# Window attention on one core: transposing the probabilities in quarters of the array, in banks shared with the values

## What was changed

The transposes of an octet become sixteen float32 matmuls of 49 x 49 by a corner of the identity, each in a quarter of the array. They write to two banks, `tv_ps`; the second of them also holds the values. So the values wait for the copy of earlier transposes, and the transposes wait for the copy of the values. TensorE's step puts the transposes between attention and output matrix. ScalarE normalises an octet in two halves, one before it copies the attended values and one at the end of its step, where the whole octet stood between the attended values and the exponentials. VectorE takes the subtraction of the maximum ahead of the statistics, and the sum and the reciprocal ahead of a residual each. Semaphore counts of the normalised input double.

```diff
-        pt_ps = ps("pt_ps", [P, 512])
-        v_ps = ps("v_ps", [P, 512])
+        tv_ps = ps("tv_ps", [P, 2, 512])
...
@@ VectorE step @@
                 if there(k + SCORE_LEAD, last):
                     maximum(g, k + SCORE_LEAD)
-                if stat is not None:
-                    take_stats(*stat[:3], stat[3])
                 if there(k + SCORE_LEAD, last):
                     below_maximum(g, k + SCORE_LEAD)
+                if stat is not None:
+                    take_stats(*stat[:3], stat[3])
                 if stat is not None:
                     take_stats(*stat[:3], stat[4])
+                if there(k + SCORE_LEAD, last):
+                    total(g, k + SCORE_LEAD)
                 if there(k + OUTPUT_LEAD, last):
                     residual(g, k + OUTPUT_LEAD, 0)
                 if there(k + SCORE_LEAD, last):
-                    total(g, k + SCORE_LEAD)
+                    inverse(g, k + SCORE_LEAD)
                 if there(k + OUTPUT_LEAD, last):
                     residual(g, k + OUTPUT_LEAD, 1)
-                if there(k + SCORE_LEAD, last):
-                    inverse(g, k + SCORE_LEAD)
...
@@ ScalarE @@
-            def normalise(g, n, gn):
+            def normalise(g, n, gn, part):
...
+                w = OW * h + QW * part
+                nc.scalar.activation(xn[j % XN_RING][:, w:w + QW, :].rearrange("p w (i j) -> p w i j", j=WIN),
                                      xs[j % STRIPS][:, :].rearrange("p (i w j) -> p w i j", i=WIN,
-                                                                    j=WIN)[:, OW * h:OW * (h + 1)],
+                                                                    j=WIN)[:, w:w + QW],
                                      ACT.Identity, bias=gn[:, 1:2], scale=gn[:, 0:1]).then_inc(xn_ready, 1)
...
             def copy_probs(g, n):
-                nc.scalar.activation(pt[n % 2][:, :, :],
-                                     pt_ps[:, :].rearrange("p (b t) -> p b t", t=PAD)[:, :, 0:TOK],
+                nc.scalar.activation(pt[n % 2][:, :, :].rearrange("p (d c) t -> p c d t", c=2),
+                                     tv_ps[:, :, :].rearrange("p c (d t) -> p c d t", t=P)[:, :, :, 0:TOK],
                                      ACT.Copy).then_inc(pt_copied, 1)
...
             def step(g, k, last=False, crossing=None):
                     copy_qk(g, k + PROJECT_LEAD)
                     copy_values(g, k + VALUE_LEAD)
+                    normalise(g, k + XN_LEAD, gn_next if ahead else gn, 0)
                     copy_attended(g, k + ATTEND_LEAD)
-                    normalise(g, k + XN_LEAD, gn_next if ahead else gn)
                     exps(g, k + SCORE_LEAD)
                     copy_probs(g, k + TURN_LEAD)
+                    normalise(g, k + XN_LEAD, gn_next if ahead else gn, 1)
...
@@ TensorE @@
-            def transposes(g, n):
+            def transposes(g, n, end):
                 pe.wait_ge(norm_done, RING * g + n + 1)
-                if n > 0:
+                pe.wait_ge(v_copied, RING * g + min(n + VALUE_LEAD - TURN_LEAD + 1, end))
+                if n + VALUE_LEAD - TURN_LEAD >= end:
                     pe.wait_ge(pt_copied, RING * g + n)
+                pe.nop(nofuse=True)
                 for d in range(HALF):
-                    last = nc.tensor.transpose(pt_ps[:, d * P:(d + 1) * P],
-                                               pnorm[n % 2][:, 2 * d:2 * d + 2, :].rearrange("p a t -> p (a t)"),
-                                               id_sb[:, :])
+                    h, e = d // 2, d % 2
+                    for a in range(2):
+                        for c in range(2):
+                            rows = slice(PAD * c, PAD * c + TOK)
+                            last = nc.tensor.matmul(tv_ps[PAD * a:PAD * a + TOK, c, P * d:P * d + TOK],
+                                                    pnorm[n % 2][rows, 4 * h + 2 * e + a, 0:TOK], id_sb[rows, rows],
+                                                    start=True, stop=True)
                 last.then_inc(pt_done, 1)
...
             def values(g, n):
                 if n > 0:
                     pe.wait_ge(v_copied, RING * g + n)
+                if n > VALUE_LEAD - TURN_LEAD:
+                    pe.wait_ge(pt_copied, RING * g + n - (VALUE_LEAD - TURN_LEAD))
...
@@ TensorE step @@
                     attend(g, k + ATTEND_LEAD, end)
+                if there(k + TURN_LEAD, end):
+                    transposes(g, k + TURN_LEAD, end)
                 if there(k + OUTPUT_LEAD, end):
                     output(g, k + OUTPUT_LEAD)
-                if there(k + TURN_LEAD, end):
-                    transposes(g, k + TURN_LEAD)
```

More of the change, by code:

```diff
@@ L184, in w_ps @@
         def w_ps(n):
-            return (sc_ps[:, 0, 0:MID], sc_ps[:, 1, 0:MID], v_ps[:, 0:MID])[n]
+            return (sc_ps[:, 0, 0:MID], sc_ps[:, 1, 0:MID], tv_ps[:, 1, 0:MID])[n]
         def strip_of(g):
@@ L275, in low_part @@
                 if more:
-                    pool.wait_ge(xn_ready, OCTETS * g + n + 2)
+                    pool.wait_ge(xn_ready, 2 * (OCTETS * g + n + 2))
                 pool.wait_ge(xh_ready, OCTETS * g + n + 1)
@@ L307, in _ @@
             pool.wait_ge(pads_ready, PADS)
-            pool.wait_ge(xn_ready, 1)
+            pool.wait_ge(xn_ready, 2)
             high_part(0)
@@ L433, in step @@
                     next(between, None)
-                if stat is not None:
-                    take_stats(*stat[:3], stat[3])
-                    next(between, None)
                 if there(k + SCORE_LEAD, last):
@@ L440, in step @@
                 if stat is not None:
+                    take_stats(*stat[:3], stat[3])
+                    next(between, None)
+                if stat is not None:
                     take_stats(*stat[:3], stat[4])
+                    next(between, None)
+                if there(k + SCORE_LEAD, last):
+                    total(g, k + SCORE_LEAD)
                     next(between, None)
@@ L496, in _ @@
             link(nc.vector.tensor_reduce(tops[:, 1:2], sc_ps[:, 1, 0:MID], AX.X, ALU.max, apply_absolute_value=True))
-            nc.vector.tensor_reduce(tops[:, 2:3], v_ps[:, 0:MID], AX.X, ALU.max,
+            nc.vector.tensor_reduce(tops[:, 2:3], tv_ps[:, 1, 0:MID], AX.X, ALU.max,
                                     apply_absolute_value=True).then_inc(tops_ready, 1)
@@ L500, in _ @@
             dve.wait_ge(tops_turned, 1)
-            link(nc.vector.tensor_reduce(top[:, :], pt_ps[0:3, 0:P], AX.X, ALU.max))
+            link(nc.vector.tensor_reduce(top[:, :], tv_ps[0:3, 0, 0:P], AX.X, ALU.max))
             link(nc.vector.tensor_scalar(top[:, :], top[:, :], 1.0 / AMAX_RANGE, AMAX_RANGE, ALU.max, ALU.min))
@@ L527, in _ @@
             nc.vector.memset(sc_ps[:, :, :], 0.0).then_inc(sc_cleared, 1)
+            nc.vector.memset(tv_ps[:, :, :], 0.0).then_inc(sc_cleared, 1)
             with dve.Fori(1, TG) as g:
@@ L555, in early @@
                     yield from group_statistics(b + 1, base)
-                    dve.wait_ge(xn_ready, OCTETS * TG * b + XN_LEAD)
+                    dve.wait_ge(xn_ready, 2 * (OCTETS * TG * b + XN_LEAD))
                     yield from scale_shift(gn_next, gn_next_ready, base)
                 def late():
-                    dve.wait_ge(xn_ready, OCTETS * TG * (b + 1))
+                    dve.wait_ge(xn_ready, 2 * OCTETS * TG * (b + 1))
                     yield from scale_shift(gn, gn_ready, base)
@@ L580, in _ @@
         def _(act):
-            def normalise(g, n, gn):
+            def normalise(g, n, gn, part):
                 j, h = n // 2, n % 2
-                if h == 0:
+                if h == 0 and part == 0:
                     act.wait_ge(x_loaded[j % STRIPS], 16 * (g + j // STRIPS + 1))
-                if n >= 2 * XN_RING:
+                if n >= 2 * XN_RING and part == 0:
                     act.wait_ge(v_done, OCTETS * g + n - 2 * XN_RING + 1)
-                nc.scalar.activation(xn[j % XN_RING][:, OW * h:OW * (h + 1), :].rearrange("p w (i j) -> p w i j", j=WIN),
+                w = OW * h + QW * part
+                nc.scalar.activation(xn[j % XN_RING][:, w:w + QW, :].rearrange("p w (i j) -> p w i j", j=WIN),
                                      xs[j % STRIPS][:, :].rearrange("p (i w j) -> p w i j", i=WIN,
-                                                                    j=WIN)[:, OW * h:OW * (h + 1)],
+                                                                    j=WIN)[:, w:w + QW],
                                      ACT.Identity, bias=gn[:, 1:2], scale=gn[:, 0:1]).then_inc(xn_ready, 1)
@@ L615, in copy_values @@
                     act.wait_ge(o_done, OCTETS * g + n - RING + 1)
-                nc.scalar.activation(vt[n % RING][:, :, :], v_ps[:, :].rearrange("p (b c) -> p b c", c=MID),
+                nc.scalar.activation(vt[n % RING][:, :, :], tv_ps[:, 1, :].rearrange("p (b c) -> p b c", c=MID),
```

(12 more changed lines are left out.)

## The program it belongs to

```python
# x: (8, 128, 224, 224) float32; mid = 64; windows of 7 x 7 = 49 tokens
h = _gn(x)                                   # 32 groups of channels, no gain
Q, K, V = (_conv1x1(h, w) for w in (wq, wk, wv))
Qw, Kw, Vw = (to_win(Q), to_win(K), to_win(V))   # (windows, 49, 64)
attn = softmax(einsum('nqc,nkc->nqk', Qw, Kw) * scale, axis=-1)
ow = einsum('nqk,nkc->nqc', attn, Vw)            # back to (B, 64, H, W)
y = _conv1x1(ow, wo)
return x + y * inv + (bn_beta - bn_mean * inv)   # batch norm with given moments
```

## Baseline

| what | before |
|---|---|
| time, median of 3 (lowest, highest) | 2344.66 us (2344.26 to 2345.48) |
| the profiled execution's time | 2342.14 us |
| its span | 2340.3 us |
| PE busy | 2192.8 us (94%) |
| DVE busy | 1977.9 us (85%) |
| ACT busy | 1886.7 us (81%) |
| POOL busy | 1661.7 us (71%) |
| mean granted TensorE clock | 0.989 |
| PE's share of the chain that ended last | 84%, issue 8% |
| transposes, 2048 matmuls | 341.1 us busy, 290 ns each |

### One profiled run, no edit

How to read it: one execution, slowest core, us unless ns; L and a number is a source line. 1 busy time by engine, 2 the same in 40 slices (tenths; PEclk the granted TensorE clock), 3 DMA queues, 4 the chain that set the end, 5 groups by cost and what they waited for, 6 DMA issues and landing times.

```text
span 2340.3 us, 172213 instructions
## 1 busy us (share of the span) xinstructions
PE 2192.8 (94%) x73735; PEld 1744.1 (75%) x73735; DVE 1977.9 (85%) x4342; ACT 1886.7 (81%) x3077; POOL 1661.7 (71%) x1546
## 2 busy tenths in 40 slices
PE   0399999999999999999999999999999999999998
PEld 0278777777778777777877887778877788777886
DVE  8878898888988889888898888888888888877666
ACT  0388878888788887788878888888878888788886
POOL 1367777777677776677767777777767777777775
PEclk9999999999999999999999999999999999999999
DMA  9657777677677776677767777677777777455552
GB/s 346 263 210 285 284 267 278 260 288 288 254 282 275 284 285 260 257 289 288 284 252 282 285 283 286 260 262 285 283 268 278 270 284 285 179 193 192 192 191 111
DMA packets 110782, 611.30 MB, mean 261 GB/s; under 512 B 13088, under 2 KB 13408, under 8 KB 110688
## 3 DMA queue, kind: packets, MB, share of 16 engines
q1 hardware_dynamic: 110688, 610.42, 69.7%
HBM read 404.85 MB, written 205.52 MB: 261 GB/s over the span
## 4 chain that ended last, share of the span: by engine, by line
PE 84%; issue 8%; POOL 4%; DVE 3%; ACT 1%; SPq 0%; DVEq 0%; POOLq 0%; ACTq 0%; DMA 0%
PE qk_ps L679 23%; PE v_ps L679 15%; PE y_ps L765 13%; PE pt_ps L687 12%; PE qk_ps L749 11%; PE sc_ps L731 10%; POOL xl L279 2%; DVE moments L376 1%; POOL xh L285 1%; POOL pnorm L292 0%; DVE stats L474 0%; ACT qk L597 0%; ACT prob L601 0%; DVE os L427 0%; ACT ot L624 0%
## 5 line engine op out<-in xcount | busy, mean ns | idle before, releaser
L292 POOL TENSOR_TENSOR pnorm<-prob,rinv 128x392 f32<-128x392 f32 x512 | 432.2, 844 | 588.7 <-DVE rinv L416 588.7
L279 POOL TENSOR_TENSOR xl<-xn,xh 128x784 f16<-128x784 f32 x512 | 835.8, 1632 | 0.6
L427 DVE SCALAR_TENSOR_TENSOR os<-y_ps,bias,xs 128x392 f32<-128x392 f32 x1024 | 628.5, 614 | 12.4 <-PE y_ps L765 9.7
L365 DVE BATCH_NORM_STATS2 stats<-st 128x392 f32 (+1 forms) x992 | 543.5, 557 | 4.0 <-DMA st<-x_dram 3.7
L588 ACT ACTIVATE xn<-xs,gn 128x784 f32<-128x784 f32 x428 | 466.6, 1091 | 63.1 <-issue 63.1
L624 ACT ACTIVATE ot<-qk_ps 128x392 f32<-128x392 f32 x512 | 271.0, 529 | 289.9 <-PE qk_ps L749 289.9
L285 POOL CAST xh<-xn 128x784 f16<-128x784 f32 x512 | 438.9, 857 | 78.8 <-ACT xn L588 78.8
L397 DVE TENSOR_REDUCE smax<-sc_ps 128x8 f32<-128x392 f32 x512 | 289.1, 565 | 207.6 <-PE sc_ps L731 193.8
L765 PE MATMUL y_ps<-ot,woT 64*64 64x196 f32 x8192 | 461.6, 334 | 2.6 <-DVE os L427 1.8
L597 ACT ACTIVATE qk<-qk_ps 128x784 f32<-128x784 f32 x512 | 421.5, 823 | 34.1 <-PE qk_ps L679 19.2
L679 PE MATMUL v_ps<-w_hi,xl 128*64 128x64 f16 x8192 | 444.2, 196 | 0.0
(11 more groups left out here) (78 smaller groups left out, 3150.2 us busy)
## 6 DMA issues: line engine op xcount, KB each, us to landing
xs<-x_dram SPq DMA_DIRECT2D x256, 784.0 KB, 5.4
out_dram<-os SPq DMA_DIRECT2D x256, 784.0 KB, 3.7
st<-x_dram SPq DMA_DIRECT2D x248, 784.0 KB, 6.7
id_sb<-ident_dram SPq DMA_DIRECT2D x1, 64.0 KB, 4.0
wo_sb<-wo_dram SPq DMA_DIRECT2D x2, 32.0 KB, 3.5
wq_sb<-wq_dram SPq DMA_DIRECT2D x1, 32.0 KB, 5.4
wk_sb<-wk_dram SPq DMA_DIRECT2D x1, 32.0 KB, 5.0
wv_sb<-wv_dram SPq DMA_DIRECT2D x1, 32.0 KB, 4.5
```

Of the source, the lines that this page charges most:

```text
L279: nc.gpsimd.tensor_tensor(slots(xl[j], w), windows(xn[j], w), slots(xh[j], w), ALU.subtract).then_inc(xl_ready, 1)
L292: nc.gpsimd.tensor_tensor(pnorm[n % 2][:, :, 0:TOK], prob[n % 2][:, :, :], rinv[n % 2][:, :].unsqueeze(2).to_broadcast([P, PAIRS, TOK]), A ...
L365: ins = nc.vector.bn_stats(stats[:, strip, c, :], st[slot][:, c * QCOL:(c + 1) * QCOL])
L427: nc.vector.scalar_tensor_tensor(po, y_ps[h][:, 0:QCOL].rearrange("p (i c) -> p i c", i=WIN), bias[:, :], px, ALU.add, ALU.add).then_inc(y ...
```

## Timing with the edit

Run time went down by 2.3%.

| what | before | changed |
|---|---|---|
| time, median (lowest to highest) | 2344.46 us (2341.86 to 2345.48) | 2286.61 us (2285.57 to 2297.49) |
| ratio, 95% interval | | 0.9765 (0.9735 to 0.9796) |
| the profiled execution's span | 2340.3 us | 2284.9 us |
| mean granted TensorE clock | 0.989 | 0.984 |

The account below looks back on a forecast made before the run. TensorE was taken to bound the steady state: a stretch of 0.46 + 0.57 + 0.29 = 1.32 us, 0.13 us less, over 512 octets 67 us. Forecast 2277 us, with a little allowed for jitter, 8 in 10 between 2235 and 2325.

Parts of the forecast that it names:

- TensorE bounds the steady state: Steady state of the kernel before: TensorE sets the pace, an octet takes 4.22 us, with gaps only around the transposes.
- sixteen quarter matmuls cost 0.46 us: TensorE's transposes: as a quarter block like the attention product they take 0.46 us in place of 0.42 us.
- one stop of 0.29 us is left behind the output matrix: TensorE, order attention, transposes, output, projection: one gap remains, put at the 0.29 us that follow the output before.
- TensorE's step gets 0.13 us shorter: TensorE's stretch of transposes, output matrix and gap before the projection: 1.32 us in place of 1.45 us, an estimate.
- the prediction's sum: TensorE from the transposes' start to the projection: 0.46 + 0.57 + 0.29 = 1.32 us, 0.13 us less than before.
- the added waits fit: TensorE's transposes: values copied 0.18 us before their new place; probabilities, 0.15 us too late before, come about 0.6 us earlier.
- Its way to a slower kernel: At TensorE's transposes: probabilities as long after attention as before, a step of 4.39 us, about 2430 us; chance of slower 0.11.
- the late 0.15 us: At the transposes' new place: in the kernel before, normalised probabilities come at 1203.08, 0.15 us too late for it.
- the multiplication: Whole run: the 0.13 us saved in TensorE's step, taken over 512 octets, makes 67 us.

## Afterwards

### Why the prediction was nearly right, and where it missed

It held that TensorE bounds the steady state. It does: with VectorE's and ScalarE's new orders alone and TensorE as before the kernel took 2340.18 us (ratio 0.9993, 0.9984 to 1.0003), while the form of TensorE's transposes (with the copy that reads them), at the same new place, moved it between 2401.92 and 2286.61 us.

It held that sixteen quarter matmuls cost 0.46 us, that one stop of 0.29 us is left behind the output matrix, and that TensorE's step gets 0.13 us shorter. In the trace the block takes 0.46 us, the stop 0.28 us, and a step went from 4.22 to 4.08 us over sixteen strips, 0.14 us less. **The main cause of the gain is that TensorE no longer changes between quarters of the array and the whole array around the transposes.** Whole-array transposes at the new place, with all the rest of the change, took 2401.92 us, slower than before, and a step of 4.35 us; there 0.17 us stand behind the transposes and another 0.28 us behind the output matrix. Of the two stops around the transposes of the kernel before, 0.28 and 0.17 us, one of 0.28 us is left, ahead of the projection; the 0.17 us are gone, and the quarter block costs 0.04 us more than the whole-array one did (0.46 and 0.42 us). It is the change and not the output matrix alone that makes this stop: with quarter transposes put back behind the output matrix, their weight loads began as its own ended. The Trainium skill, "TensorEngine Tiling (Array Packing)", section "Key Properties", has the rule: "Changing tiling mode (not just tile) drains the TensorE". The traces agree where long work went before: 0.28 us behind the output matrix, 0.17 us behind whole-array transposes, nothing between blocks of quarters.

It did not ask what the new place is worth by itself. With quarter transposes put back behind the output matrix the projection followed after 0.06 us, and the two blocks took 1.22 us in place of 1.31 us; yet that kernel took 2306.52 us, since once in four steps, in the first step of each pass of TensorE's loop, TensorE stood 0.48 us ahead of the projection. So the form has 0.09 us of the gain of 0.14 us a step by itself, and the new place the rest (4.08 us against 4.13 us a step), by another way than the prediction's sum.

It held that the added waits fit, thanks to VectorE's earlier sum and reciprocal. In the steady steps they fit: values' copy and normalised probabilities were ready 0.15 and 0.21 us ahead of the transposes. It put the probabilities about 0.6 us earlier; against the start of the attention they came 0.36 us earlier (ready 0.25 us after it, 0.61 us before), which was enough. Its way to a slower kernel was that the probabilities come too late for the transposes, with a step of 4.39 us and 2430 us. That sum adds the late 0.15 us to a step of the kernel before (4.24 us, one step's length) and does not take off the 0.13 us that the change was to save; by the prediction's own terms it is 4.22 - 0.13 + 0.15 = 4.24 us and some 2355 us, an estimate. With VectorE's old order in the changed kernel it was slower, 2359.49 us and 4.23 us a step, near that sum, but by chance, as the loss is mainly at another place: the subtraction came late, so ScalarE's exponentials and the copy of Q and K behind them did, and the attention, which needs that copy, began 0.55 us after the scores in place of 0.41 us; the transposes lost only 0.08 us more. Over the last image, for which VectorE takes no statistics, its step was 4.11 us, 4.06 us in the changed kernel. Whether ScalarE had to normalise in halves was not tried.

The step that failed is the multiplication: 0.13 us over all 512 octets, 67 us. The part after the fifth strip gave more, 69.4 us over 488 octets where 0.13 us make 63 us, but the end gave 2.3 us back and the start 11.65 us: the fifth strip was stored at 173.31 us, at 161.66 us before. In that stretch TensorE stood for 2 us and more at a time, and ran on the lower clock behind such stands (mean granted clock 0.87 from 100 to 180 us, 0.96 before). The long start came with quarter transposes at either place (173.3 and 173.8 us) and not with whole-array ones (161.7 to 164.5 us); with whole arrays in the fill steps alone, and quarters in the first pass of the loop, it was 171.6 us. The page of the profile points to code: the instruction queue q8 moved 16 packets of 16 KB, 13 before. The Trainium skill, "Runtime: NRT & Kernel Launch", section "Instruction fetch mechanics", says that an engine's instructions are refilled in blocks of 16 KiB; the packets agree (0.21 MB in 13). The trace bears out that the stands are waits for such packets: five of the six stands of over 0.6 us end 1.2 to 1.5 us after one landed, the first (up to 105.8 us) does not. Why the packets come late is open. The forecast of 2277 us was 10 us low for the long start, and the time lay in its range; without the 6 us that the steady part gave beyond the sum, the miss would have been some 16 us, so a part of the nearness is luck.

### What to carry to other kernels

Where an engine bounds, read the stops between its blocks, not only the blocks: here sixteen small matmuls that keep the array's division beat four large ones that change it. A gain per step is worth what the loop repeats; steps that run for the first time, as in the fill, can pay for longer code (11.65 us here). And an order of the other engines that brings nothing by itself may be what a shorter step needs: the same TensorE code without VectorE's new order was 0.76% slower than the kernel before.

### What was not expected of the hardware

A change of the array's division does not cost the same everywhere; the stop goes with what went before it: 0.28 us behind the output's matmuls (341 ns each), 0.17 us behind whole-array transposes (290 ns), 0.05 to 0.06 us behind quarter matmuls of 49 columns (208 to 224 ns), and 0.03 to 0.04 us between the values, in halves of the array (196 ns), and the scores in quarters. The means of these matmuls in the changed kernel, from its groups by line (line, engine, operation, count, then busy us and mean ns, then idle before):

```profile
L782 PE MATMUL y_ps<-ot,woT 64*64 64x196 f32 x8192 | 466.6, 341 | 3.5 <-issue 3.5
...
L766 PE MATMUL qk_ps<-pt,vt 49*64 49x49 f32 x16384 | 354.7, 224 | 14.6 <-ACT qk L601 13.3 <-ACT pt L612 0.8 <-issue 0.4
...
L701 PE MATMUL tv_ps<-id_sb,pnorm 49*49 49x49 f32 x16384 | 299.4, 208 | 11.4 <-POOL pnorm L292 10.7 <-issue 0.6
```

Whether it is the length itself that sets the stop was not tried.

A stand of TensorE of 2.35 us early in the work, up to 132.22 us, was followed by the lower granted clock (0.50 from 133 to 135 us, the 1.2 GHz level; a pair of the values' weight loads took 0.20 us there, 0.12 us at the full clock), so a short stop cost more than itself. Not every such stand was: with the quarter transposes put back behind the output matrix, one of 2.04 us, up to 160.92 us, was followed by a granted clock of 1.00 (160 to 170 us). The kernel before, with a mean of 0.96 from 100 to 180 us, was on the lower clock there in one stretch only, from about 101 to 108 us.
